# One-core transformer chain: A's bias additions gated, B's head reordered, the second mixture begun inside the attention's end

## What was changed

On GpSimd the last part subtraction of n = 3 waits for the first `negate`, the additions of A's output bias wait for the third, and the base bias additions of the second mixture wait for the last low part. At B's head the first q, k and their turning come before tiles 4 and 5, tiles 6 and 7 are turned in step 0, and the constants are made before the last `mixed` of the first mixture. In the last group each step takes the statistics of one finished tile. `variances` and the root of the first half come in step T - 3, its scales and normalisations in step T - 2, its tokens in the last step. The second mixture begins with `hidden(0)`, `base(0)`, `base(1)` and then calls `attention_end`, which holds the last outputs and the last context.

```diff
--- before.py
+++ after.py
@@ -509,11 +509,14 @@
                     pool.wait_ge(s_p2, n + 1)
+                    if n == 3:
+                        pool.wait_ge(s_ch, 5)
                     pool.tensor_tensor(parts[:, n % 2, 2, :], r32, parts[:, n % 2, 1, :], ALU.subtract).then_inc(s_p3, 1)
...
             pool.wait_ge(s_xr, 16 * 6)
+            pool.wait_ge(s_ch, 15)
             for t in range(T):
@@ -550,6 +553,7 @@
             steps(step)
+            pool.wait_ge(s_lo, G * T * R)
             add_base_bias(xnat, 3, bb)
@@ -734,34 +738,44 @@
                 exponentials(0)
+                if not exists(*before(g, t, 1)):
+                    tokens(2, 6, 7)
                 exponentials(1)
-                if not end:
-                    values(u + 1, par if t < T - 1 else 1 - par, t2)
+                if end:
+                    tokens(3, 0, 1)
+                    exponentials(2)
+                    high(0)
+                    high(1)
+                    exponentials(3)
+                    tokens(3, 2, 3)
+                    high(2)
+                    high(3)
+                    context_high(*before(g, t, 1))
+                    return
+                values(u + 1, par if t < T - 1 else 1 - par, t2)
                 high(0)
...
                     high_part(g + 1, t, 1 - par)
-                if not end:
-                    turned(u + 1, t2, par if t < T - 1 else 1 - par)
+                turned(u + 1, t2, par if t < T - 1 else 1 - par)
                 exponentials(2)
...
                 high(3)
+                if last and t == T - 3:
+                    root(3, 0)
...
             values(0, 0, 0)
+            turned(0, 0, 0)
             tokens(2, 4, 5)
-            turned(0, 0, 0)
-            tokens(2, 6, 7)
             steps(step)
-            root(3, 0)
+            gate(1, 0)
             context_high(G - 1, T - 1)
-            tokens(3, 0, 1, 2, 3)
+            hidden_turned(1, 0)
             root(3, 1)
-            gate(1, 0)
             tokens(3, 4, 5, 6, 7)
-            hidden_turned(1, 0)
             gate(1, 1)
@@ -783,7 +797,7 @@
-            def scales(phase, half):
+            def variances(phase, half):
@@ -792,6 +806,13 @@
                 nc.vector.tensor_scalar(nrm[:, 0, c], mv[:, c, 1], EPS, None, ALU.add).then_inc(s_st, 1)
+            def scales(phase, half):
+                if (phase, half) != (3, 0):
+                    variances(phase, half)
+                nrm = norms[phase][2]
+                c = slice(half * T // 2, (half + 1) * T // 2)
                 dve.wait_ge(s_sq, 2 * phase + half + 1)
@@ -1017,6 +1038,20 @@
+            def group_factor(g, par):
+                nc.vector.tensor_copy(factor[:, par, :], factors[:, ds(g, 1), :].rearrange("p o a -> p (o a)")).then_inc(s_fcr, 1)
+            def constants_b():
+                dve.wait_ge(s_tab, 48)
+                link(nc.vector.tensor_copy(mask[:], mask32))
+                dve.wait_ge(s_top, 16)
+                nc.vector.scalar_tensor_tensor(factors[:, :, 0], tops[:, 0, :], SC_B / (HEADROOM * HEADROOM), tops[:, 1, :],
+                                               ALU.mult, ALU.mult)
+                nc.vector.scalar_tensor_tensor(factors[:, :, 1], tops[:, 2, :], 1.0 / (HEADROOM * WSCALE), tops[:, 3, :],
+                                               ALU.mult, ALU.mult).then_inc(s_fct, 1)
+                dve.wait_ge(s_fct, 1)
+                group_factor(0, 0)
             attended(0, 1, 2, 3)
@@ -1046,6 +1081,7 @@
             low_tokens(2, 3)
+            constants_b()
             mixed(0, x, 6, 7)
@@ -1082,9 +1118,6 @@
                                         ALU.mult).then_inc(s_nb, 1)
-            def group_factor(g, par):
-                nc.vector.tensor_copy(factor[:, par, :], factors[:, ds(g, 1), :].rearrange("p o a -> p (o a)")).then_inc(s_fcr, 1)
@@ -1135,31 +1168,54 @@
                     dve.wait_ge(s_fcr, g + 1)
+                if end:
+                    maximum(u, 0, n, par)
+                    low(u - 1, 3, (one[1] + 1) * P)
+                    maximum(u, 1, n, par)
+                    maximum(u, 2, n, par)
+                    invert(u, 0)
+                    low(u, 0, n)
+                    maximum(u, 3, n, par)
+                    low(u, 1, n)
+                    invert(u, 1)
+                    low(u, 2, n)
+                    low(u, 3, n)
+                    add(u - 2, two[1], par)
+                    context_low(*one)
+                    final_statistics(two[1])
+                    return
                 maximum(u, 0, n, par)
...
                     dequantise(g + 1, t)
-                if not end:
-                    rope_cos(u + 1, t2)
-                    rope_sin(t2)
+                rope_cos(u + 1, t2)
+                rope_sin(t2)
                 maximum(u, 1, n, par)
                 invert(u, 0)
-                if not end:
-                    values_low(u + 1, par if t < T - 1 else 1 - par, t2)
+                values_low(u + 1, par if t < T - 1 else 1 - par, t2)
+                if last and t == T - 2:
+                    scales(3, 0)
                 maximum(u, 2, n, par)
...
                 maximum(u, 3, n, par)
-                if not end:
-                    turned(u + 1, t2, par if t < T - 1 else 1 - par)
-                else:
-                    final_statistics(0, 1)
+                if not exists(*one):
+                    low_tokens(6, 7)
+                turned(u + 1, t2, par if t < T - 1 else 1 - par)
+                if last and t == T - 2:
+                    normal(3, xnat, 0, 1)
                 low(u, 1, n)
+                if last and t == T - 2:
+                    normal(3, xnat, 2, 3)
                 invert(u, 1)
...
                     context_low(*one)
+                if last and t >= 2:
+                    final_statistics(two[1])
+                if last and t == T - 3:
+                    variances(3, 0)
                 if t == T - 1 and not last:
@@ -1168,37 +1224,21 @@
-            dve.wait_ge(s_tab, 48)
-            link(nc.vector.tensor_copy(mask[:], mask32))
-            dve.wait_ge(s_top, 16)
-            nc.vector.scalar_tensor_tensor(factors[:, :, 0], tops[:, 0, :], SC_B / (HEADROOM * HEADROOM), tops[:, 1, :],
-                                           ALU.mult, ALU.mult)
-            nc.vector.scalar_tensor_tensor(factors[:, :, 1], tops[:, 2, :], 1.0 / (HEADROOM * WSCALE), tops[:, 3, :],
-                                           ALU.mult, ALU.mult).then_inc(s_fct, 1)
-            dve.wait_ge(s_fct, 1)
-            group_factor(0, 0)
             rope_cos(0, 0)
             rope_sin(0)
-            normal(2, x, 4, 5)
             values_low(0, 0, 0)
-            normal(2, x, 6, 7)
+            normal(2, x, 4, 5, 6, 7)
+            turned(0, 0, 0)
             low_tokens(4, 5)
-            turned(0, 0, 0)
-            low_tokens(6, 7)
             steps(step)
-            final_statistics(2, 3)
-            low(G * T - 1, 2, S)
-            low(G * T - 1, 3, S)
-            scales(3, 0)
-            normal(3, xnat, 0, 1, 2, 3)
+            route(1, 0)
             add(G * T - 2, T - 2, (G - 1) % 2)
-            final_statistics(4, 5, 6)
+            final_statistics(T - 2)
             context_low(G - 1, T - 1)
             add(G * T - 1, T - 1, (G - 1) % 2)
-            final_statistics(7)
+            final_statistics(T - 1)
             scales(3, 1)
             normal(3, xnat, 4, 5, 6, 7)
-            route(1, 0)
             for p in range(1, T // 2):
@@ -1220,6 +1260,8 @@
                         pe.wait_ge(s_xl, t - 1)
+                    elif phase == 3 and t < 2:
+                        pe.wait_ge(s_ql, G * T * 2)
                     elif phase == 3 and t in (4, 5):
@@ -1525,21 +1567,24 @@
                 base(1)
-                tokens(2 * q + 1, 4, 5, 6, 7)
+                between()
                 for p in range(1, T // 2):
                     hidden(p)
-                    turn_hidden(p - 1)
+                    if p > 1 or q == 0:
+                        turn_hidden(p - 1)
                     base(2 * p)
                     low_rank(p - 1)
-                    if between and p == T // 2 - 1:
+                    if q == 0 and p == T // 2 - 1:
                         tokens(2, 0, 1)
                     base(2 * p + 1)
-                    if between and p == T // 2 - 1:
+                    if q == 0 and p == T // 2 - 1:
                         tokens(2, 2, 3)
+                    elif q == 1 and p == 1:
+                        tokens(3, 4, 5, 6, 7)
                 turn_hidden(T // 2 - 1)
...
-            mixture(0, (wbT, raT, bT, bb), xTw, True)
+            mixture(0, (wbT, raT, bT, bb), xTw, lambda: tokens(1, 4, 5, 6, 7))
@@ -1642,30 +1687,42 @@
                     project_all(u + 1, *after(g, t), par if t < T - 1 else 1 - par)
+                if not exists(*one):
+                    tokens(2, 6, 7)
                 keys(g, t, 1, par)
...
```

(26 more changed lines are left out.)

## What the kernel has to compute

```python
x = x + attn_a(layernorm(x), wq, bq, wk, bk, wv, bv, wo, bo)     # softmax(q k^T / 4) v, then @ wo + bo
x = x + ffn(layernorm(x), W_base, b_base, W_router, A, B)
x = x + attn_b(layernorm(x), scales, qw)                         # w = (qw - 8) * scale; rope; softmax; @ w_o
x = x + ffn(layernorm(x), W_base, b_base, W_router, A, B)

def ffn(x):                                                      # 8 experts, top 2, rank 16
    base = x @ W_base.T + b_base
    rw, sel = top_k(x @ W_router.T, 2); rw = softmax(rw)
    return base + 2 * einsum('ter,te,eor->to', x @ A, w(rw, sel), B)
```

## The kernel as it stood

| what | value |
|---|---|
| median of 3 runs | 1547.84 us (1547.13 to 1555.8) |
| the profiled execution: its time, its span | 1559.53 us, 1557.7 us |
| TensorE matmul busy | 1463.0 us (94%) |
| VectorE busy | 1233.5 us (79%) |
| ScalarE, GpSimd busy | 872.3 us (56%), 253.5 us (16%) |
| granted TensorE clock: 112 to 140 us, 577 to 594 us, 1476 to 1512 us | 0.88, 0.80, 0.91 |
| GpSimd's eight additions of A's output bias | from 128.34 us, 9.84 us together |
| VectorE's chain L889 to L895 at 101.95 us | 0.19, 0.18, 0.19, 0.20 us |
| the same four at 129.30 us | 0.36, 1.20, 1.20, 1.20 us |

### Its profile

How to read it: one execution, slowest core, us unless ns; L and a number is a source line. 1 busy time by engine, 2 the same in 40 slices (tenths; PEclk the granted TensorE clock), 3 DMA queues, 4 the chain that set the end, 5 groups by cost and what they waited for, 6 DMA issues and landing times.

```text
span 1557.7 us, 23614 instructions
## 1 busy us (share of the span) xinstructions
PE 1463.0 (94%) x7962; PEld 704.9 (45%) x7962; DVE 1233.5 (79%) x2578; ACT 872.3 (56%) x1472; POOL 253.5 (16%) x193
## 2 busy tenths in 40 slices
PE   6899999999999997998998999999999999999978
PEld 3342333333333554554554544545545545545444
DVE  3688888888883687887887887987878878968873
ACT  2236677767677134664664664665655645646630
POOL 3212000000000222212212212212112212111020
PEclk8989999999999997999999999999999999999999
DMA  3892000000001253666675674674674665643621
GB/s 98 152 159 94 1 1 0 0 0 0 0 1 20 56 140 90 127 145 130 121 151 123 129 158 110 130 157 99 136 146 108 138 137 123 135 82 70 113 55 54
DMA packets 351756, 143.68 MB, mean 92 GB/s; under 512 B 314680, under 2 KB 324408, under 8 KB 351648
## 3 DMA queue, kind: packets, MB, share of 16 engines
q1 hardware_dynamic: 351664, 142.50, 43.4%
HBM read 58.66 MB, written 6.19 MB: 42 GB/s over the span
## 4 chain that ended last, share of the span: by engine, by line
PE 75%; DVE 14%; ACT 5%; issue 3%; DMA 1%; SPq 0%; DVEq 0%; ACTq 0%
PE ps L1549 9%; PE ps L1551 9%; PE ps L1550 9%; PE ps L1310 8%; PE ps L1363 7%; PE ps L1349 7%; PE ps L1630 4%; PE ps L1511 4%; PE ps L1632 3%; PE ps L1631 3%; ACT hl L733 2%; DVE mx L879 2%; DVE hl L1098 2%; PE ps L1242 2%; PE ps L1474 2%
## 5 line engine op out<-in xcount | busy, mean ns | idle before, releaser
L725 ACT ACTIVATE x<-ps,nmb,factor 128x128 f32<-128x128 f32 (+7 forms) x256 | 211.4, 831 | 290.5 <-DVE nmb L1083 290.5
L879 DVE TENSOR_REDUCE mx<-ps 128x1 f32<-128x512 f32 x512 | 327.1, 685 | 56.8 <-PE ps L1310 54.7
L633 ACT ACTIVATE proj<-ps 128x1024 f32<-128x1024 f32 x256 | 248.6, 1021 | 105.5 <-PE ps L1349 104.6
L1098 DVE SCALAR_TENSOR_TENSOR hl<-x,rden,hl 128x128 f16<-128x128 f32 (+7 forms) x256 | 208.2, 813 | 4.8 <-ACT hl L733 4.2
L733 ACT ACTIVATE hl<-x,rden 128x128 f16<-128x128 f32 (+7 forms) x256 | 184.1, 767 | 23.3 <-DVE rden L1094 22.5
L1081 DVE TENSOR_REDUCE nmr<-ps 128x1 f32<-128x128 f32 (+7 forms) x256 | 191.6, 748 | 0.0
L1310 PE MATMUL ps<-ks,qs 96*128 (+1 forms) x512 | 184.1, 389 | 6.3 <-DVE mx L879 4.8
L531 POOL TENSOR_TENSOR tmp<-tmp 128x640 f32<-128x640 f32 x64 | 98.5, 1539 | 540.9 <-DVE tmp L1077 540.9
L1549 PE MATMUL ps<-wh,xTh 128*128 128x256 f16 (+1 forms) x512 | 167.5, 327 | 0.0
L1550 PE MATMUL ps<-wl,xTh 128*128 128x256 f16 (+1 forms) x512 | 167.3, 327 | 0.0
L1551 PE MATMUL ps<-wh,xTl 128*128 128x256 f16 (+1 forms) x512 | 167.2, 327 | 0.0
(11 more groups left out here) (165 smaller groups left out, 2179.5 us busy)
## 6 DMA issues: line engine op xcount, KB each, us to landing
scale<-sp_n SPq DMA_DIRECT2D x32, 384.0 KB, 4.3
st<-in_L_attn_b_qw_q_dram SPq DMA_DIRECT2D x32, 256.0 KB, 2.8
st<-in_L_attn_b_qw_o_dram SPq DMA_DIRECT2D x32, 256.0 KB, 2.9
scale<-so_n SPq DMA_DIRECT2D x32, 256.0 KB, 3.5
qs<-scratch SPq DMA_DIRECT2D x18, 256.0 KB, 8.3
hlT<-hl SPq DMA_TRANSPOSE x256, 3.4
scratch<-pieces SPq DMA_DIRECT2D x5, 768.0 KB, 8.0
xnat<-attn_a_hidden_state_dram SPq DMA_DIRECT2D x8, 256.0 KB, 4.9
```

Of the source, the lines that this page charges most:

```text
L633: nc.scalar.activation(pbuf[:, e % 4, :].rearrange("p (b n) -> p b n", b=2), ps[:, b:b + 2, :], ACT.Exp, scale=float(HD) ** -0.5).then_inc ...
L725: nc.scalar.activation(pr[:, h, 0:n], flat(2 * (h % 2), n), ACT.Exp, bias=nmb[:, h:h + 1], scale=factor[:, par, 0:1], accum_out=den[:, h:h ...
L879: nc.vector.tensor_reduce(mx[:, f, k // 2, k % 2:k % 2 + 1], ps[:, bank(k), :], AX.X, ALU.max).then_inc(s_mx, 1)
L1098: nc.vector.scalar_tensor_tensor(hl[:, h, n:2 * n], pr[:, h, 0:n], rden[:, h:h + 1], hl[:, h, 0:n], ALU.mult, ALU.subtract).then_inc(s_lo, 1)
```

## Timing with the edit

Run time stayed within half a per cent, down by 0.49%.

The changed kernel takes 1545.53 us against 1553.6 us (medians of 22 runs each): ratio 0.9951, interval 0.9934 to 0.9967, which is 7.6 us less (5.1 to 10.3 us); the two medians alone differ by 8.1 us. So it is faster, by a little under half of the 16.5 us that were forecast. The median of before was 1547.84 us in its first three runs and 1553.6 us in 22, so the forecast time of 1532 us also stood on a base that was 5.8 us low.

A forecast was written before the change was run, and what follows sets the result against it. TensorE, or something it waits for, was taken to set the end in each of three places. Savings 6.5 + 2 + 8 = 16.5 us from 1547.84 us gave 1531.3, rounded to 1532 us, range 1526 to 1540.

The forecast's parts named there:

- A, forecast 6.5 us: A's head: holding GpSimd back from VectorE's negate chain returns about 1.8 us at the cast and 4.7 us near 129 us.
- the first collision: A's head: GpSimd's work slows the 128x16 cast to 2.03 us against 0.19 us; holding it back returns about 1.8 us.
- The second collision: Near 129 us, under eight additions of A's bias: 11.68 us against 6.96 us a half later; 4.7 us expected back.
- B's head, forecast 2 us saved: TensorE's 2.65 us wait shrinks through early constants (0.6 us) and earlier first q, k; 2 us net of tiles 6 and 7.
- B's end, forecast 8 us: First hidden and two base products (8.8 us) fill 10.5 us of losses; 1.2 us remain, 1.5 us added VectorE and ScalarE work.
- a restart at the half clock: B's end: after the 6.56 us wait seven matmuls take 0.43 instead of 0.22 us; 1.5 us counted as saved.
- The strongest way to the other side: Last two steps: added work delays maxima, TensorE stalls at half clock, additions beside the router hold up the rest; about 1551 us.
- the 20 us swing: In the adverse case B's end costs 12 us instead of giving 8.

## Looking back

### Why the forecast of 16.5 us was wrong, and 7.6 us came

The change measured 7.6 us less (ratio 0.9951, 0.9934 to 0.9967), and the time was 1545.53 us where 1526 to 1540 us were forecast. Of the distance to 1532 us, 5.8 us are the base: three runs of the kernel before gave 1547.84 us and 22 gave 1553.6 us. The rest is the gain, which was forecast at 16.5 us. Its three parts, each alone in the kernel before, measured 0.9946 for the gates in A, 0.9983 for the end and 1.0016 for B's head. Their product is 0.9945, so nothing is lost between the parts.

**The main cause is GpSimd kept out of VectorE's small operations in A.** GpSimd's last part subtraction and its additions of A's output bias were made to wait for VectorE's chain of five operations. These two gates alone gave 8.4 us (5.6 to 11.2), as much as the whole change. The cast of 128x16 numbers took 2.03 us under GpSimd's subtraction of 128x1024 and 0.20 us without it, and TensorE's wait for the chain was 3.24 us and then 1.41 us. The Trainium skill bears on this in "SBUF — State Buffer", section "Who interferes with whom": VectorE and GpSimd share a pair of ports, a copy or a cast can use it, an operation with two inputs in SBUF contends with a GpSimd operation that reads SBUF, and whoever comes second blocks until the other's instruction is done. The traces agree: casts, a copy and operations with two such inputs, of at most 32 columns, took 0.9 to 2.0 us beside GpSimd's work, and in B's end the statistics (0.68 us) and the additions that read PSUM (0.74 us) kept their time beside GpSimd's bias additions.

**A, forecast 6.5 us, measured 8.4 us: right in mechanism, wrong in its account.** I priced the first collision (under the part subtraction) at the 1.8 us of the cast, and the second (under the bias additions) at 4.7 us as if it came in every execution. The gate on the subtraction alone measured 6.8 us, the gate on the additions alone 2.6 us. The first collision costs more than the cast: from the first operation of the first chain to that of the second it took 29.8 us in all four kernels without the first gate and 26.8 to 27.0 us in all four with it. That is 3 us, and the granted clock from 60 to 85 us was 0.86 without the gate and 0.93 with it. The second collision is not fixed: GpSimd's additions start when a load lands, at 126.5 to 130.8 us in the traces, and the operations of VectorE's chain began between 124 and 133 us. The traces show both cases. From the first operation of the first chain to the transposed weights, the two executions in which the additions met the chain took 431.6 and 432.1 us, one without any gate in which they missed took 423.9 us, the one with the second gate alone 426.1 us. With the first gate it took 423.2 us (first gate alone) and 422.5 to 423.4 us (three with both). The second collision itself is priced from the third chain to the fourth: 30.7 and 31.2 us in the two that met, 25.1 us in the six others, so 5.6 to 6.1 us with the half clock behind it. The one without any gate missed it by luck: from 85 to 110 us its granted clock was 1.00, against 0.86 in the three others without the first gate, and its chain came 2 us sooner.

The first gate takes the place of this luck. Counted from the start of the first chain, the third chain ended after 54.8 to 55.8 us in the four traces with it, and the additions began after 55.9 to 59.0 us, when their load had landed. With the second gate alone the chain ended after 58.3 us, and in the three traces without any gate the additions began after 56.4 to 57.4 us. In the three traces with both gates the load, not the second gate, released the additions, by 0.2 us in the closest. So of the 6.8 us of the first gate (3.7 to 9.8) 3 us come every time. That the rest is the second collision, missed where it would have happened, is argued from these traces: two of three without a gate show it, which is too few for a rate.

**B's head, forecast 2 us saved, measured 2.5 us lost (from 0.3 saved to 5.4 lost): this step failed.** I said that the constants would be ready before and counted their 0.6 us as hidden. They were put beside GpSimd's subtraction of a weight's low part, the very collision that the gates remove in A. Two of them took 1.07 and 1.01 us instead of 0.17 us each, and the last two residual tiles came 1.6 us later. TensorE's longest wait there was 4.76 us; with the constants put back, the rest of the change kept, it was 3.79 us, and the first scores came 1.5 us earlier. (With the old order it was 2.65 us. All its waits of over 0.1 us from 55 us after A to the first scores were 4.2 to 5.2 us in the five traces with the old head, 5.8 us with the changed one and 5.0 us with the constants back.) The new order of q, k did earn something: with the constants put back the first scores stood 87.7 us after A, against 89.3 to 89.7 us in the five traces with the old head, and 89.2 us with the head as it was changed. But tiles 6 and 7 now come behind the first scores. At the end of B's first group one trace with the constants back stood at 198.6 us and the five old ones at 199.4 to 200.3 us, so of the 2 us net that I forecast 0.8 to 1.7 us are seen. The collision took them back. That the head alone came out slower, and not equal, is not clear of the measurement.

**B's end, forecast 8 us, measured 2.6 us (from 0.5 lost to 5.7 saved): the largest miss.** I had counted 10.5 us as gone (waits of 1.99, 6.56 and 0.45 us and 1.5 us of half clock), less 1.2 us for the last context and 1.5 us for what VectorE and ScalarE take on. The waits did go, and the one for the last context was 1.26 us. The term that was wrong is the last one: in its place TensorE waits 5.0 us more (1.53, 1.32, 1.98 and 0.16 us), which alone leaves 4.2 us of the 8. TensorE's idle rows in the last 112 us fell only from 11.4 to 8.6 us, and they are the same to 0.03 us in three traces with the new end and lie between 11.3 and 11.5 us in five with the old one. The new waits: 1.53 us for the low part of the context, behind four normalisations and scales on VectorE; 2.90 us where it was 1.58 us, for an exponential of the last step, whose maximum stands on VectorE behind the same work and one more statistics operation; 1.98 us before the second turned hidden tile. The last one I had not seen in the diff. The exponential of the router's second pair stands behind the copies of tokens 4 to 7 on ScalarE. VectorE's next row waited 5.19 us for it, as ScalarE's timeline of the changed kernel shows:

```profile
1511.23 1.09 ACT L573 ACTIVATE xT<-ps 128x512 f32<-128x512 f32 x2 [0.32 <-PE ps L1268]
1512.34 1.28 ACT L663 ACT_TABLE_LOAD   x1
1513.63 0.20 ACT L663 ACTIVATE rts<-rts 128x2 f32<-128x2 f32 x1
```

I had also counted 1.5 us for a restart at the half clock as surely won. The end took 170.65, 172.3 and 175.4 us in three traces of the new order at granted clocks of 1.00, 0.99 and 0.97, against 176.1 to 176.3 us in five of the old one at 0.97. So the half clock went altogether in one of three. In the slowest of them it stood behind the new waits: the granted clock was 0.53 from 1479 to 1482 us, behind the wait of 2.89 us, and 0.50 from 1529.6 to 1533 us, behind that of 1.98 us.

**The sum.** Taking the terms as they came out, 8.4 + 2.6 - 2.5 = 8.5 us, against 7.6 us measured. Of the 8.0 us between this and the forecast, 4.5 us fell in the head and 5.4 us in the end, and A gave 1.9 us more. The strongest way to the other side, stalls in the last two steps and additions beside the router, did occur: those additions slowed two casts to 0.92 and 0.91 us and one comparison to 1.21 us, off the critical path, and the stalls came to 4.4 us, not to the 20 us swing that I had given it.

### What to carry to other kernels

Look for large GpSimd operations beside VectorE's tiny ones on the critical chain: a few operations of 16 columns held 8.4 us here, and the same placement, made anew elsewhere by moving small work "earlier", kept the first scores back by 1.5 us. Where such a meeting depends on when a load lands, one trace shows either case, so price it by several. When work fills a wait, list what each engine must now finish before each later wait and count the new waits one by one: at B's end 9.0 us of TensorE's waits went and 6.2 us of others came.

### What the runs showed of the hardware that I had not expected

A collision's price depends on the larger operation's length: 0.19 us operations took 1.20 us each under additions of 1.26 to 1.29 us, and one took 2.03 us under a subtraction of 2.12 us. Each operation of the chain lost one whole addition: they started 1.23 us apart, as GpSimd's next one began in between.

Executions of one kernel differed by over 10 us. The granted clock of the whole execution goes with it: 0.990 in a run of the kernel before of 1544.44 us, 0.978 in one of 1559.17 us; how much of this is the second collision in A, which also lowers the clock, is not shown. The same 614 matmuls of a group took 106.05 us at a granted clock of 1.00 and 107.80 us at 0.98, and a group that had such a stretch was followed by others with one (112.6 to 113.2 us for each of four groups in a row, 110.9 us for the undisturbed). Comparing two traces end to end gave 16.2 us where 22 runs of each gave 7.6 us.
